# A filter bias written into the accumulators by ScalarE instead of TensorE, and vector products placed behind the messages

**Profiler page.** How to read it: one execution, slowest core, us unless ns; L and a number is a source line. 1 busy time by engine, 2 the same in 40 slices (tenths; PEclk the granted TensorE clock), 3 DMA queues, 4 the chain that set the end, 5 groups by cost and what they waited for, 6 DMA issues and landing times. The chain is left out here.

```text
span 4774.4 us, 45449 instructions
## 1 busy us (share of the span) xinstructions
PE 3799.9 (80%) x14521; PEld 2080.7 (44%) x14565; DVE 2429.5 (51%) x3613; ACT 1059.1 (22%) x2372; POOL 2306.3 (48%) x1969
## 2 busy tenths in 40 slices
PE   7978879899437777727568599999999954999993
PEld 6864334444213333324356344444444443444441
DVE  8742568888745555550211477777777721000001
ACT  1121012222100000011122155555555420000000
POOL 3777768888347777657577244444444301000002
PEclk9999989999768888858789799999999966999997
DMA  2010155555455555424321222333232206132112
GB/s 73 3 38 2 35 135 154 157 157 154 95 143 150 149 148 150 127 77 148 90 61 10 62 84 84 87 88 88 85 84 86 70 6 243 71 123 88 73 68 74
DMA packets 233363, 456.13 MB, mean 96 GB/s; under 512 B 91495, under 2 KB 104959, under 8 KB 232974
## 3 DMA queue, kind: packets, MB, share of 16 engines
q0 software_dynamic: 120000, 305.04, 24.9%
q1 hardware_dynamic: 113230, 149.31, 9.6%
HBM read 399.69 MB, written 53.76 MB: 95 GB/s over the span
## 5 line engine op out<-in xcount | busy, mean ns | idle before, releaser
L2239 PE MATMUL edges_sum_p<-edges_msg,edges_hot 128*125 128x512 f32 x1408 | 618.9, 592 | 1.6 <-DVE all_XT L2117 1.6
L1373 PE MATMUL sums_sum_p<-sums_msg,sums_hot 128*125 128x512 f32 x720 | 460.9, 734 | 179.4 <-DVE sums_msg L1306 179.3
L983 POOL DMA_INDIRECT scores_xl<-XL,scores_recs x360 | 501.9, 1394 | 136.8 <-issue 109.4
L1275 POOL DMA_INDIRECT sums_xl<-XL,sums_idx x360 | 463.7, 1288 | 158.9 <-issue 87.7
L1648 PE MATMUL moe_up_p<-moe_xt,moe_W 128*128 128x512 f32 (+1 forms) x1280 | 502.2, 554 | 1.1 <-ACT moe_xt L1672 1.1
L169 POOL DMA_INDIRECT rec<-sent_recs,sent_place x330 | 400.9, 1215 | 197.6 <-issue 101.2
L2032 POOL DMA_INDIRECT edges_rows_g<-T,edges_idx x352 | 416.2, 1182 | 156.2 <-issue 86.1
L169 POOL DMA_INDIRECT rec<-sent_recs,all_place x320 | 384.1, 1200 | 201.6 <-issue 100.3
L2239 PEld LDWEIGHTS edges_sum_p<-edges_msg,edges_hot 128*125 128x125 f32 x1408 | 257.4, 188 | 300.7 <-issue 300.7
L1723 POOL DMA_INDIRECT all_XN<-moe_y,moe_fetch x20 | 24.1, 1205 | 730.8 <-PEq L1717 725.3
L1648 PEld LDWEIGHTS moe_up_p<-moe_xt,moe_W 128*128 128x128 f32 x1280 | 245.1, 192 | 259.2 <-issue 250.5
(11 more groups left out here) (413 smaller groups left out, 6166.1 us busy)
## 6 DMA issues: line engine op xcount, KB each, us to landing
moe_W<-in_L_ffn_W SPq DMA_DIRECT2D x16, 1024.0 KB
moe_W<-in_L_ffn_w_gate SPq DMA_DIRECT2D x8, 2048.0 KB, 8.2
moe_W<-in_L_ffn_w_up SPq DMA_DIRECT2D x8, 2048.0 KB, 12.9
moe_W<-in_L_ffn_w_down SPq DMA_DIRECT2D x8, 2048.0 KB, 18.2
moe_rows<-moe_zeros SPq DMA_DIRECT2D x1, 8192.0 KB, 24.8
all_XN<-moe_rows SPq DMA_DIRECT2D x8, 1024.0 KB, 14.1
moe_y<-moe_y_sb SPq DMA_DIRECT2D x8, 1024.0 KB, 19.8
scores_xl<-XL,scores_recs POOLq DMA_INDIRECT x360, 3.8
```

The source lines that it names most:

```text
L983: nc.gpsimd.indirect_dma_start(out=xl[:, b, q, :], out_offset=None, in_=XL_dram[:, :], in_offset=IndirectOffsetOnAxis(ap=recs[:].bitcast(U ...
L1275: nc.gpsimd.indirect_dma_start(out=xl[:, r, q, :], out_offset=None, in_=XL_dram[:, :], in_offset=IndirectOffsetOnAxis(ap=idx[:, r, q:q + 1 ...
L1373: nc.tensor.matmul(sum_p[b][0:TR, 0:D], hot[:, b, q], msg[:, b, q, 0:D], start=(q == 0), stop=(q == Q - 1))
L2239: last = nc.tensor.matmul(sum_p[0:TR, part * 512:(part + 1) * 512], hot[:, b, q], msg[:, b, q, F1 + part * 512:F1 + (part + 1) * 512], sta ...
```

**Old kernel.**

| what | us |
|---|---|
| median of 3 runs (lowest, highest) | 4778.96 (4778.67, 4781.91) |
| the profiled execution, its own time | 4776.61 |
| its span | 4774.4 |
| stretch 2745 to 3810, the edge loop: length | 1065 |
| PE busy in it | 1057.06 |
| DVE busy in it | 830.02 |
| ACT busy in it | 576.57 |
| POOL busy in it | 448.61 |
| granted PE clock in it (share of full speed) | 1.00 |
| message products on DVE (L2106, L2108, L2109), one of each | 1.221, 0.681, 1.748 |
| ACT idle before L2162 in one group | 4.92 |
| splitting of the bias in the setup, DVE (2715.65 to 2720.43) | 4.8 |

**Computes.**

```python
sj = xs[idx_j]; vj = xv[idx_j]
o0b = einsum('efi,ei->ef', vj, Yv) / sqrt(3)
h = shifted_softplus(f_ij @ Wf1 + bf1)
W = (h @ Wf2 + bf2) * rcut_ij[:, None]
m_s = stack([sj * Y0, o0b]) * W[:, :2 * F]
m_v = stack([sj[:, :, None] * Yv[:, None, :], vj * Y0]) * W[:, 2 * F:4 * F, None]
agg = segment_sum(concatenate([m_s, m_v, ...]), idx_i)
```

**Patch.** ACT writes the bias in f32 into `w_p`, 128x1024 at a time (two banks each), once DVE has read the previous filter; the bias is broadcast to all partitions when it is loaded. PE's filter product adds onto it, after a first product of zeros ahead of the loop. PE's bias products and the splitting into bf16 go away. DVE's `prepare` is divided into `hots` (before the messages) and `dots`, which is now done behind the messages and the softplus, one group further ahead. The core of the diff:

```diff
@@ -2015,8 +2013,7 @@
                     sp.dma_start(wf1[first:first + F_RBF, q], Wf1).then_inc(loaded, 16)
                 sp.dma_start(wf2_in[:], Wf2[:, 0:4 * F1]).then_inc(loaded, 16)
                 sp.dma_start(bf1_c[:], bf1.rearrange("(p o) -> p o", o=1)).then_inc(loaded, 16)
-                for k in range(3):
-                    sp.dma_start(bf2_in[k:k + 1, :], bf2[0:4 * F1].unsqueeze(0)).then_inc(loaded, 16)
+                sp.dma_start(bf2_in[:], bf2[0:4 * F1].unsqueeze(0).broadcast_to([P, 4 * F1])).then_inc(loaded, 16)
                 sp.wait_ge(loaded, 16 * n_loads)
 
             @block.gpsimd
@@ -2053,15 +2047,6 @@
                     o.mark(nc.vector.tensor_copy(wf2[:, slot], wf2_in[:, pick]))
                     o.mark(nc.vector.tensor_copy(bf2_r[:, slot * F1:(slot + 1) * F1], bf2_in[:, pick]))
                 o.settle()
-
-                for k in range(3):
-                    o.link(nc.vector.tensor_copy(bf2_k[k][:], bf2_r[:]))
-                    if k < 2:
-                        o.link(nc.vector.tensor_tensor(bf2_r[:], bf2_r[:], bf2_k[k][:], ALU.subtract))
-                o.link(nc.vector.tensor_scalar(bf2_s[0:3], bf2_k[0][:], part[:, 0:1], None, ALU.mult))
-                for k in (1, 2):
-                    o.link(nc.vector.scalar_tensor_tensor(out=bf2_s[0:3], in0=bf2_k[k][:], scalar=part[:, k:k + 1],
-                                                          in1=bf2_s[0:3], op0=ALU.mult, op1=ALU.add))
 
                 sq = vy[:].rearrange("p q i f -> p (q i f)")[:, 0:G1 * Q]
                 o.link(nc.vector.tensor_tensor(norm[:], recf[:, :, 2], recf[:, :, 2], ALU.mult))
@@ -2082,15 +2067,19 @@
                     nc.vector.scalar_tensor_tensor(out=ht[:], in0=hx[:], scalar=0.0, in1=ab[:], op0=ALU.max,
                                                    op1=ALU.add).then_inc(h_made, 1)
 
-                def prepare(i, c):
+                def hots(i, c):
 
                     n, b, k = at(i, c)
-                    o = Order(dve, chain, n * 3)
                     rec = recs[:, n, :].rearrange("p (q w) -> p q w", q=Q)
                     for q in range(Q):
                         last = nc.vector.tensor_scalar(hot[:, b, q], m.iota_row[:, 0:TR], rec[:, q, 1:2], rec[:, q, 5:6],
                                                        ALU.is_equal, ALU.mult)
                     last.then_inc(hot_made, 1)
+
+                def dots(i, c):
+                    n, b, k = at(i, c)
+                    o = Order(dve, chain, n * 3)
+                    rec = recs[:, n, :].rearrange("p (q w) -> p q w", q=Q)
                     dve.wait_ge(gathered[b], k * (16 * Q) + 16 * Q)
                     v = rows_g[:, b, :, F1:D].rearrange("p q (i f) -> p q i f", i=3)
                     o.link(nc.vector.tensor_tensor(vy[:], v, mid(rec[:, :, 2:5], 3, F1), ALU.mult))
@@ -2122,12 +2111,14 @@
                     if add_last:
                         add(i, c - 1)
                     if next1:
-                        prepare(i, c + 1)
+                        hots(i, c + 1)
                         messages(i, c + 1)
                     if next2:
                         softplus(i, c + 2)
+                        dots(i, c + 2)
 
                 softplus(0, 0)
+                dots(0, 0)
                 step(0, -1, add_last=False)
                 step(0, 0, add_last=False)
                 step(0, 1)
@@ -2175,11 +2166,23 @@
                                                         ACT.Copy, scale=rec[:, q, 2 + k:3 + k])
                     last.then_inc(vector_made, 1)
 
+                def bias(i, c, first=False):
+
+                    n, b, k = at(i, c)
+                    if first:
+                        act.wait_ge(w_cleared, 1)
+                    else:
+                        wait_apart(act, rows_used[(c - 1) % 2], at(i, c - 1)[2] + 2, made_past)
+                    for h in range(2):
+                        nc.scalar.copy(w_p[:, h * 1024:(h + 1) * 1024].rearrange("p (q f) -> p q f", q=2),
+                                       mid(bf2_r[:], 1, 2)).then_inc(bias_kept, 1)
+
                 def step(i, c, next1=True, next2=True, next3=True):
                     if next2:
                         keep(i, c + 2)
                     if next2:
                         hidden(i, c + 2)
+                        bias(i, c + 2)
                     if next1:
                         vectors(i, c + 1)
                     if next3:
@@ -2189,6 +2192,7 @@
                 stage(0, 0)
                 keep(0, 0)
                 hidden(0, 0)
+                bias(0, 0, first=True)
                 stage(0, 1)
                 step(0, -1, next1=True)
                 step(0, 0)
@@ -2216,16 +2220,15 @@
                         last = nc.tensor.matmul(h_p[:, q * P:(q + 1) * P], wf1[0:Q * REC1, q], ft[:], start=True, stop=True)
                     last.then_inc(h_done, 1)
 
-                def filters(i, c, used=True):
+                def filters(i, c):
                     n, b, k = at(i, c)
-                    if used:
-                        pe.wait_ge(rows_used[(c - 1) % 2], at(i, c - 1)[2] + 2)
-                    for q in range(Q):
-                        nc.tensor.matmul(w_p[:, q * 512:(q + 1) * 512], ones_b[:], bf2_s[:], start=True, stop=False)
                     pe.wait_ge(h_made, n + 1)
                     for q in range(Q):
+                        if q % 2 == 0:
+                            pe.wait_ge(bias_kept, n * 2 + (q // 2 + 1))
                         last = nc.tensor.matmul(w_p[:, q * 512:(q + 1) * 512], ht[:, q * P:(q + 1) * P],
-                                                wf2[:].rearrange("p k f -> p (k f)"), start=False, stop=True)
+                                                wf2[:].rearrange("p k f -> p (k f)"), start=False, stop=True,
+                                                skip_group_check=True)
                     last.then_inc(w_done, 1)
 
                 def sums(i, c, part, added_before):
@@ -2246,13 +2249,16 @@
                     if next2:
                         turn(i, c + 2)
                     if next1:
-                        filters(i, c + 1, used=now)
+                        filters(i, c + 1)
                     if next2:
                         hidden(i, c + 2)
                     if now:
                         sums(i, c, 0, not first)
                         sums(i, c, 1, not first)
 
+                for q in range(Q):
+                    last = nc.tensor.matmul(w_p[:, q * 512:(q + 1) * 512], zeros[:, 0:P], zeros[:], start=True, stop=True)
+                last.then_inc(w_cleared, 1)
                 turn(0, 0)
                 hidden(0, 0)
                 step(0, -1, now=False)
```

More of the change, by code:

```diff
@@ L1970, in conv_edges @@
         bf1_c = s.sb("bf1_c", [P, 1])
[L1971 to L1976, removed]
+        bf2_in = s.sb("bf2_in", [P, 4 * F1])
+        bf2_r = s.sb("bf2_r", [P, 4 * F1])
         norm = s.sb("norm", [P, G1 * Q])
@@ L1999, in conv_edges @@
         root_made, act_past, wf1_zero = s.sem("root_made"), s.sem("act_past"), s.sem("wf1_zero")
+        bias_kept, made_past, w_cleared = s.sem("bias_kept"), s.sem("made_past"), s.sem("w_cleared")
+        zeros = s.sb("zeros", [P, 4 * F1], BF16)
         (loaded, prep, sq_made, norm_made, idx_ready, hot_made, f_staged, f_turned, f_kept, h_done, h_ln,
@@ L2005, in conv_edges @@
         recf = recs[:].rearrange("p g (q w) -> p (g q) w", q=Q)
-        n_loads = 3 + 3 + Q
+        n_loads = 4 + Q
         with s.block() as block:
@@ L2041, in _ @@
                 nc.vector.memset(wf1[:], 0.0).then_inc(wf1_zero, 1)
-                o.mark(nc.vector.memset(bf2_s[:], 0.0))
+                o.mark(nc.vector.memset(zeros[:], 0.0))
                 for part_ in agg:
                     o.mark(nc.vector.memset(part_, 0.0))
-                o.mark(nc.vector.memset(ones_b[:], 1.0))
                 o.mark(nc.vector.memset(half[:], 0.5))
-                for k in range(3):
-                    o.mark(nc.vector.tensor_scalar(part[:, k:k + 1], m.iota_col[0:3, 0:1], float(k), None, ALU.is_equal))
                 dve.wait_ge(loaded, 16 * n_loads)
```

**Outcome.** The kernel now needs 1.8% more time.

| | us |
|---|---|
| before, median of 4 runs (lowest, highest) | 4779.5 (4778.67, 4781.91) |
| after, median of 4 runs (lowest, highest) | 4864.35 (4861.63, 4871.77) |
| ratio, 95% interval | 1.0179 (1.0162 to 1.0197) |

The account below looks back on a forecast made before the run. Two 12.17 us chains, TensorE's work and one through ACT, were taken to bound each edge group; the ACT chain would become 12.17 - 0.86 + 1.9 + 0.1 = 13.3. Kernel: 4779 + 99 - 5 = 4873 us, range 4838 to 4902.

Parts of the forecast that it names:

- Two chains of equal length before: Edge loop before: TensorE, 99% busy, and a chain from transpose through ACT to the next transpose both take 12.17 us a group.
- The last link: Edge loop, from ACT's staging copy to TensorE's next transpose: taken as 0.50 us.
- The copies, 1.9 us together: ACT's two 128x1024 bias copies, in series between hidden layer and vector parts: about 0.95 us each back to back.
- The wait for free accumulators, 0.1 us: ACT's copies wait for VectorE's messages, ending 7.35 us after the transpose, ACT being ready at 7.3: 0.1 us at most.
- The first link of the chain: Edge loop, transpose to ACT's first hidden-layer operation: 5.50 us before, less 0.86 for the bias products taken off TensorE.
- The sum: New group period 12.17 - 0.86 + 1.9 + 0.1 = 13.3 us; whole kernel 4779 + 99 - 5 = 4873 us.
- The step from 12.17: Edge loop's period grows by 1.15 us a group to 13.3, times 86 groups +99 us.
- The splitting of the bias: Setup ahead of the edge loop: splitting the bias into bf16 goes away, saving 4.8 us.
- the other links: Edge loop, ACT: hidden layer to vector parts 2.67 us without the copies, vector parts to staging copy 3.50 us.
- The way to the other side, 4700 us,: Copies run in ACT's 4.9 us idle before the hidden layer; TensorE alone bounds at 11.3 us a group; faster: chance 0.06.
- The move of the vector products: VectorE's vector products go behind the messages, which then follow the filters at once; the move gains nothing more.
- The clock: TensorE waits about 2 us a group for staged records; a lower granted clock there could add some 10 us.

**Why the prediction was right, and where its terms were off.**

The forecast was 4873 us in a range of 4838 to 4902; measured were 4864.35.

**The main cause**: ACT's two bias copies, 1.9 us a group, stand in series between the hidden layer and the copy that stages the next group's records, and PE can't transpose those records, nor go on to the filters behind them, before that. PE was relieved of 0.86 us of bias products a group, and stood still for 1.60 us instead. A group took 13.15 or 13.25 us, where it had taken 12.17 and PE's own work is now 11.30. The 0.25 to 0.34 beside the 1.60 are PE's too: from the transpose to the hidden layer it takes 3.63 or 3.72 us after a wait and 3.54 where it runs on, and the sums 7.03 ahead of a wait and 6.87 where the next transpose follows at once. This is shown: with all copies kept and only the staging copy moved ahead of them, the kernel took 4692.16 us and PE didn't wait, so neither the writing into PSUM nor the single filter buffer costs the time; the same move in the kernel before took 4775.27 beside 4776.14, so it is worth next to nothing by itself.

**Two chains of equal length before.** The prediction held that PE, 99% busy, wasn't alone in bounding the loop, and that a chain through ACT was exactly as long, 12.17 us. The chain was real, but its length was read 0.18 too long. The last link, staging copy to transpose, was taken as 0.50 us. After the change, with PE waiting, it measured 0.32; the other 0.18 had been PE ending its own sums. So before, PE's own work bounded the loop alone (with the staging copy ahead, and so out of the chain, a group still took 12.17, and PE was busy 898.06 of 900 us for 898.07), and the ACT chain stood 0.18 below it, at 11.99. This is the largest mis-sized term: 0.18 x 86 = 15 us too many.

**The copies, 1.9 us together.** Measured 1.90 from the start of the copies to the start of the vector parts, so 0.95 for each, and 1013 ns for one by itself. The row of before gave the 1012 ns of one such copy, not the 0.95; the runs bear it out. The Trainium skill, page "ScalarE: Activation LUTs", section "What ACT_TABLE_LOAD costs", gives 186 ns + 0.833 ns an element for an ACTIVATE with immediate scale and bias, and an overlap of 93 ns back to back: by that page an estimate of 1039 ns for 1024 elements, and 0.95 us from one to the next. The trace's copies, COPY rows and not ACTIVATE, agree within 3%.

**The wait for free accumulators, 0.1 us.** It didn't show: the copies wait for VectorE in no group of the loop by the profile. In a group read closely, VectorE's last message product had ended 0.12 us before the copies began, and they came 0.67 us after ACT's last hidden-layer operation had begun, about as the vector parts had (0.63). The first link of the chain, transpose to hidden layer, was 4.72 and 4.81 in turn where 4.64 was forecast.

**The sum.** Forecast 4.64 + 2.67 + 0.1 + 1.9 + 3.5 + 0.5 = 13.3; measured 4.72 + 2.71 + 1.90 + 3.51 + 0.32 = 13.16 in one group, 13.25 in every other. The step from 12.17 was taken as 1.15 (its terms give 1.14) and was 1.03 on average. The first three groups of the loop added 4.9 us, where three steady ones add 3.1. The splitting of the bias saved 4.8 us as forecast (16.2 us became 11.4), but the wider load of the bias took some 0.9 of that back. That the total is only 9 us off is in part luck, as the errors are of both signs: the last link and the wait were together some 24 us too much, the first link some 11 too little, and the other links, the start of the loop and the load of the bias together some 8.

**The way to the other side, 4700 us,** was ACT taking up the copies in its 4.9 us of idle time. The order of the program forbade it: VectorE's last message product, which frees the accumulators, ended 2.6 us after that idle time (3286.52, the hidden layer began at 3283.93). The time was reached by another way, which the prediction didn't name: with the copies where they are and the staging copy moved into the idle time, 4692.16 us, 11.30 us a group, by PE's own work alone.

**The move of the vector products** was said to gain nothing more than that the messages follow the filters at once. In the kernel before it is worth nothing (4780.91 us beside 4776.14, ratio 1.0001, 0.9987 to 1.0015). Beside the copies it is worth 36 us: with the products left ahead of the messages, the kernel took 4900.47 us. Its edge loop was 37.8 us longer; 23 of them go with copies that wait 0.49 us in every other group, and 14.5 with a clock that fell in nine groups. The prediction didn't price this.

**The clock** was given some 10 us, for a wait of about 2 us a group. After the change PE waited 1.60 us a group and kept a granted clock of 1.00 in the steady loop, so it cost nothing there.

**What to carry to other kernels.**

An engine that is 99% busy may have a second chain beside it that is nearly as long; before work is moved off the busy engine, follow one period from an instruction to its next instance through the other engines, and see where in their program order the new work will stand. Idle time helps only if it lies where the new work is ready: here ACT was idle ahead of the hidden layer, and the copies could only run after it. What the next round of the busy engine needs (here a copy of 0.26 us) belongs ahead of work that it needs later; then the same change gained 84 us (4692.16 beside 4776.14) instead of losing 85.

**What was not expected of the hardware.**

PE's clock held through some idle gaps and not through others. With 1.60 us of waiting in each group the granted clock stayed 1.00. With gaps of 2.15 and 1.60 in turn (the vector products ahead of the messages) it fell in 9 groups of the steady loop, to the lower level of 1.2 GHz, each time for some 3.4 us, at a cost of 1.6 us. It fell each time at the end of a longer gap (2.02 once, 2.15 or 2.16 in the others), in every eighth or tenth group; behind the other gaps of the same length it didn't fall. Why these and not those, no run here shows.

The same work takes a different time from one execution to another: in the profiled executions the first transpose of the edge stage came at 2730.6 us in the kernel before, at 2736.3 with the vector products alone moved and at 2737.9 with the staging copy alone moved, though nothing ahead of it differs. Single executions of this kernel say nothing on differences of 10 us (19 of them lie between 4764.24 and 4793.26); the periods inside the loop, of which the same ones repeat within 0.01 us nearly throughout, do.

ACT writing 128x1024 from SBUF into PSUM took 1013 ns, and reading it from PSUM into SBUF 1012 ns. The Trainium skill, page "ScalarE: Activation LUTs", section "Step-by-step: what each stage is for", has it that ScalarE writes faster to PSUM than to SBUF. These two rows differ in source as well as in destination, and show no gain for the pair.
